# Second block of a two-layer token tower: four heads' outputs in one PSUM tile, and 16 overlapping steps per image

## The chip, the core and the metric

The program runs on one core of a Trainium2 chip. The metric is the device time of one launch in microseconds (us); lower is better. The engines are TensorE (PE: matmuls and transposes, with PEld for its weight loads), VectorE (DVE), ScalarE (ACT), GpSimd (POOL) and SyncE (SP, which starts the transfers). Each engine works through its own queue in order, and semaphores are the only thing that holds one engine back for another.

## What is computed

The whole program is a token mixer, an attention block with layer norm, a ternary feed-forward layer with layer norm, a second attention block with layer norm, and a mixture of experts. The change lies in the third stage, called Block01, which does the feed-forward layer and the second attention for 16 images of 256 tokens and 512 features:

```python
q_x = round(x / scale).clip(-128, 127) * scale          # scale: row maximum / 127
x2 = layernorm(x + q_x @ ternary(weight) + bias)
q, k, v = x2 @ Wq + bq, x2 @ Wk + bk, x2 @ Wv + bv      # 16 heads of 32, 4 groups of k and v
p = softmax(causal(rope(q) @ rope(k).T / sqrt(32)))
h3 = layernorm(x2 + concat_heads(p @ v) @ Wo)
```

## The kernel before

`block01` works on one image per **segment**. A segment holds the heads of image b, the front work of image b+1 (the stages whose names begin with `f_`: quantise, feed-forward, norm, q, k and v products, rotation, transposes) and the output product and norm of image b-1 (`g_`). Every engine's queue is written by the same function, `run_segment`, which walks through steps s = 0, 1, ... and calls for each step the head stages that the engine has, at a lag: scores `sc` (PE) and maxima `mx` (DVE) of head s, exponentials `ex` (ACT) of head s-1, transposes of the probabilities `pt` of head s-2 (PE transposes, ACT copies the rounded half `b_pTh`, DVE makes the remainder `b_pTl`), and the product with the values `pv` of head s-3 (PE). In the text, sc(s), mx(s) and so on are these stages for head s, and T is the moment at which PE starts the scores of a step.

After a head's `pv`, ACT copies its 32 output rows and its 32 rows of row sums out of PSUM (`read`, lag 4); v carries 32 columns of ones beside its 32 columns of values, so a `pv` has 64 weight columns. Once in four heads, DVE takes the reciprocal of 128x256 sums and POOL multiplies (`divide`), then ACT and POOL split the result into a rounded half and a remainder (`split`). The lag makes a segment 16 + 4 + 1 = 21 steps long: in the last five steps no new head is started, and the next segment starts with an empty pipeline. The table `BETWEEN` says at which step a front or output stage stands, the same step on all engines.

Where the engines meet: sc(s) waits for mx(s-2), `pt` on PE for `ex`, `pv` on PE for the remainder `b_pTl`. The front stages share two PSUM banks (`b_misc`) in turn: a stage on PE waits in `bank` until DVE has emptied the bank two uses ago, and the q, k and v products (`project`) wait until both halves of the transposed x have been split by ACT and DVE (`f_xT`). The scores of an image's first head wait until the last transposed q and k have been split (`f_hT`).

Of the kernel before, what the change touches and what calls it, by code (L numbers as in the profile page):

```python
# [1047 lines left out]
def run_segment(seg, h):  # L1048

    heads = 0 <= seg.b < B if isinstance(seg.b, int) else True  # L1050
    for s in range(NH1 + LAG + 1):
        for name, k in (("read", s - LAG), ("sc", s), ("mx", s), ("ex", s - 1), ("pt", s - 2), ("pv", s - 3)):
            if heads and name in h and 0 <= k < NH1:
                h[name](seg, k)
        if heads and "divide" in h and s >= LAG and (s - LAG) % 4 == 3:
            h["divide"](seg, (s - LAG) // 4)
        if heads and "split" in h and s > LAG and (s - LAG) % 4 == 0:
            h["split"](seg, (s - LAG) // 4 - 1)
        for name in BETWEEN.get(s, []):
# [3 lines left out]
            if stage in h:  # L1063
                h[stage](seg) if stage == name else h[stage](seg, int(name[-1]))


def all_segments(eng, h):
    run_segment(Segment(-1, "front", 1), h)
    run_segment(Segment(0, "front", 0), h)
    with eng.Fori(0, (B - 2) // 2) as i:  # L1070
        run_segment(Segment(i * 2 + 1, "all", 1), h)
        run_segment(Segment(i * 2 + 2, "all", 0), h)
    run_segment(Segment(B - 1, "back", 1), h)
    run_segment(Segment(B, "back", 0), h)
# [1318 lines left out]
```

## Time and profile before

| what | us |
|---|---|
| median of 3 runs (lowest, highest) | 3993.76 (3969.09, 3993.96) |
| the profiled execution, as timed | 3920.27 |
| its span from first to last instruction | 3918.4 |
| Block01 in it | 1860 to 2918 |

Times below are read from the profiled execution, in us from its start. "Granted clock" is the share of TensorE's full clock (2.4 GHz) that the chip gave it; it has two levels, 1.00 and 0.50 (1.2 GHz), and a figure between them is a mean over a stretch that holds both. A row's busy time counts overlapping matmuls once. A bracket at the end of a timeline row says how long the engine had been idle and which instruction let it go on.

### The profile page before, as it was taken

How to read it: one execution, taken by the hardware profiler on the slowest of the kernel's cores; microseconds unless marked ns; L12 is line 12 of the kernel's file. 1: busy time of each engine (PE TensorE's matmuls, PEld its weight loads, DVE VectorE, ACT ScalarE, POOL GpSimd, SP SyncE). 2: the span in 40 equal slices, each digit the busy share in tenths (PEclk: the TensorE clock that was granted, in tenths of full speed). 3: DMA queues.
4: the chain of work that ended last, by engine and by line, in shares of the span. 5: the costliest groups of instructions: out<-in, count | busy, mean ns of one | idle time of the engine just before them, and what ended most of it. 6: DMA issues, size and time to landing. Idle time of an engine off the chain costs nothing. (4 is left out here: it accounts for less than half of the span.)

```text
span 3918.4 us, 60095 instructions
## 1 busy us (share of the span) xinstructions
PE 3189.6 (81%) x18782; PEld 2723.1 (69%) x18798; DVE 2600.0 (66%) x6751; ACT 1683.3 (43%) x4404; POOL 998.8 (25%) x1259
## 2 busy tenths in 40 slices
PE   4759999999999999998689889888965398898840
PEld 4758888888888888887577677776752277777730
DVE  9966666666666666666567767777745246666645
ACT  5523333333333333333446665565643124444412
POOL 0003333333333333332122222222210602222235
PEclk9999999999999999999768888898857599999975
DMA  2230000000000000000100000000021003544536
GB/s 85 73 99 7 17 16 16 16 16 16 16 16 16 16 16 16 16 16 17 47 12 22 22 11 22 11 22 22 6 76 43 17 1 112 178 171 166 171 113 193
DMA packets 121347, 190.28 MB, mean 49 GB/s; under 512 B 74865, under 2 KB 77554, under 8 KB 115090
## 3 DMA queue, kind: packets, MB, share of 16 engines
q1 hardware_dynamic: 106642, 147.96, 11.3%
q0 software_dynamic: 14592, 41.04, 3.8%
q8 instruction: 43, 0.70, 0.1%
q14 instruction: 70, 0.57, 0.0%
HBM read 131.22 MB, written 57.75 MB: 48 GB/s over the span
## 5 line engine op out<-in xcount | busy, mean ns | idle before, releaser
L833 POOL TENSOR_TENSOR turn<-turn 128x256 f32<-128x256 f32 x272 | 198.6, 730 | 863.8 <-DVE turn L893 863.8
L771 ACT ACTIVATE qh<-turn 128x256 fp32r<-128x256 f32 x240 | 100.4, 418 | 515.8 <-POOL turn L833 515.8
L430 PE MATMUL proj<-xTh,wqh 128*128 128x256 f32 x1024 | 303.8, 297 | 0.0
L431 PE MATMUL proj<-xTl,wqh 128*128 128x256 f32 x1024 | 293.5, 287 | 0.0
L432 PE MATMUL proj<-xTh,wql 128*128 128x256 f32 x1024 | 293.2, 286 | 0.0
L430 PE MATMUL acc<-woh,oTh 128*128 128x512 f32 x512 | 224.7, 439 | 23.1 <-DVE oTl L966 18.8
L800 ACT ACTIVATE prob<-prob,mx 128x128 f32<-128x128 f32 (+1 forms) x512 | 226.2, 445 | 39.5 <-DVE mx L959 39.5
L1340 ACT ACTIVATE b_prob<-b_prob,b_mx 128x128 f32<-128x128 f32 (+1 forms) x512 | 202.4, 445 | 82.2 <-DVE b_mx L1516 78.9
L430 PE MATMUL b_sc<-b_kTh,b_qTh 32*128 32x256 f32 (+1 forms) x512 | 179.9, 361 | 50.7 <-DVE b_mx L1516 37.4
L838 POOL TENSOR_TENSOR ql<-turn,qh 128x256 fp32r<-128x256 f32 x240 | 176.6, 736 | 133.7 <-ACT qh L771 133.7
L420 PE MATMUL kps<-vv,s 128*128 128x64 f32 x512 | 136.2, 422 | 87.5 <-DVE s L296 46.1
L1523 DVE TENSOR_TENSOR b_pTl<-b_pTp,b_pTh 128x384 fp32r<-128x384 f32 x256 | 142.2, 556 | 93.8 <-ACT b_pTh L1347 93.4
L432 PE MATMUL acc<-woh,oTl 128*128 128x512 f32 x512 | 202.8, 396 | 0.0
L430 PE MATMUL e_gu<-e_xTh,e_wh 128*128 128x512 f32 x496 | 195.5, 394 | 8.4 <-issue 8.4
L432 PE MATMUL e_gu<-e_xTh,e_wl 128*128 128x512 f32 x496 | 195.0, 393 | 8.4 <-issue 8.4
L431 PE MATMUL acc<-wol,oTh 128*128 128x512 f32 x512 | 201.7, 394 | 0.0
L966 DVE TENSOR_TENSOR oTl<-oTp,oTh 128x256 fp32r<-128x256 f32 x256 | 108.4, 424 | 140.5 <-ACT oTh L795 138.8
L431 PE MATMUL e_gu<-e_xTl,e_wh 128*128 128x512 f32 x496 | 195.3, 394 | 7.8 <-issue 7.8
L431 PEld LDWEIGHTS proj<-xTl,wqh 128*128 128x128 f32 x1024 | 199.6, 195 | 0.6
L430 PEld LDWEIGHTS proj<-xTh,wqh 128*128 128x128 f32 x1024 | 199.3, 195 | 0.6
L432 PEld LDWEIGHTS proj<-xTh,wql 128*128 128x128 f32 x1024 | 199.2, 194 | 0.0
L430 PE MATMUL b_oTp<-b_pTh,b_vh 128*64 128x256 f32 (+1 forms) x512 | 161.6, 316 | 42.0 <-DVE b_pTl L1523 40.4
(371 smaller groups left out, 10549.5 us busy)
## 6 DMA issues: line engine op xcount, KB each, us to landing
e_wraw<-in_wexp SPq DMA_DIRECT2D x24, 1536.0 KB
ys<-e_yb SPq DMA_DIRECT2D x23, 1024.0 KB, 5.3
h<-kout SPq DMA_DIRECT2D x16, 512.0 KB, 3.9
xs<-h SPq DMA_DIRECT2D x32, 256.0 KB, 3.4
res<-h SPq DMA_DIRECT2D x32, 256.0 KB, 3.7
h<-res SPq DMA_DIRECT2D x16, 512.0 KB, 2.8
b_x<-h SPq DMA_DIRECT2D x16, 512.0 KB, 4.0
h<-b_y SPq DMA_DIRECT2D x16, 512.0 KB, 3.0
```

Of the source, the lines that this page charges most:

```text
L420: mm = pe.matmul(kps[chunk % 4][:, h, :], s1[chunk % S_BUFS][:, h], vv[n % 2][:, j * HC + h, :], start=True, stop=one)
L430: pe.matmul(out, lhs[0], rhs[0], start=start, stop=False)
L431: pe.matmul(out, lhs[0], rhs[1], start=False, stop=False)
L432: return pe.matmul(out, lhs[1], rhs[0], start=False, stop=stop)
L771: act.activation(q[h % 2][0][:, :], products(NKV + h)[0], ACT.Copy).then_inc(rope_hi, 1)
L800: ins = act.activation(prob[h % 2][:, a:b], prob[h % 2][:, a:b], ACT.Exp, bias=mx[:, h % 2, t:t + 1], scale=-1.0, accum_out=sums[:, h % 2, ...
L833: pool.tensor_tensor(a, a, b, ALU.add).then_inc(rope_sum, 1)
L838: pool.tensor_tensor(lo, products(r)[0], hi.bitcast(F32), ALU.subtract).then_inc(rope_lo, 1)
L966: dve.tensor_tensor(oT[1][:, :], oTp[:, 0:S], oT[0][:, :].bitcast(F32), ALU.subtract)\
L1340: ins = act.activation(prob[s % 4][:, a:b], prob[s % 4][:, a:b], ACT.Exp, bias=mx[:, s % 4, t:t + 1], scale=-1.0)
L1523: dve.tensor_tensor(pT[s % 2][1][:, :], pTp[s % 2][:, 0:3 * P], pT[s % 2][0][:, :].bitcast(F32), ALU.subtract).then_inc(pt_lo, 1)
```

## The change

- **Output path.** The ones beside the values go; v is now one row of 608 columns per tile that holds zeros but for the values, and a `pv` takes 128 of its columns, cut so that the head's 32 values stand at its own place and zeros elsewhere. Four heads of a group accumulate in one PSUM tile `oTp[g % 2]`. The row sums come from `ex` (`accum_out`). Per group, DVE inverts 128x8 sums (`invert`), ACT widens them to 128x256 (`widen`), PE transposes those twice into the other half of the same PSUM tile (`spread`), ACT copies that (`read`), and DVE multiplies (`divide`). The copies per head and the multiply on POOL go.
- **Steps.** A segment has 16 steps. Stages whose lag reaches past the end are done in the first steps of the next segment, so heads follow each other without a break from image to image.
- **Places of the other stages.** `BETWEEN` becomes `PLAN`, with a place for each engine. On PE a front stage mostly stands one step ahead of the same stage on DVE.
- **A buffer.** The feed-forward result before its norm gets its own tile `b_z`.

```diff
-BETWEEN = {1: ["f_quant"], 2: ["g_out0", "g_out1"], 3: ["f_qT"], 4: ["g_norm", "f_ffn"], 6: ["f_norm"],
-           7: ["f_xT"], 8: ["f_q0"], 9: ["f_kv0"], 12: ["f_q1"], 13: ["f_kv1"], 15: ["f_hT0"], 17: ["f_hT1"]}
-LAG = 4
+PLAN = {
+    "pe": {1: ["f_qT"], 3: ["f_ffn"], 5: ["g_out0"], 6: ["g_out1"], 8: ["f_xT"], 9: ["f_q0"], 10: ["f_kv0"],
+           11: ["f_q1"], 12: ["f_kv1"], 13: ["f_hT0"], 14: ["f_hT1"]},
+    "act": {9: ["f_xT"], 11: ["f_kv0"], 13: ["f_kv1"], 14: ["f_hT0"], 15: ["f_hT1"]},
+    "pool": {0: ["f_quant"], 5: ["f_norm"], 8: ["g_norm"], 10: ["f_q0"], 11: ["f_kv0"], 12: ["f_q1"],
+             13: ["f_kv1"]},
+    "dve": {0: ["f_quant"], 2: ["f_qT"], 4: ["f_ffn"], 6: ["g_out0"], 7: ["g_out1", "f_norm"], 8: ["g_norm"],
+            9: ["f_xT"], 10: ["f_q0"], 11: ["f_kv0"], 12: ["f_q1"], 13: ["f_kv1"], 14: ["f_hT0"], 15: ["f_hT1"]},
+}
+HEAD_LAGS = {"sc": 0, "mx": 0, "ex": 1, "pt": 2, "pv": 3}
+GROUP_LAGS = {"invert": 5, "widen": 5, "spread": 6, "read": 6, "divide": 7, "split": 8}
...
-    for s in range(NH1 + LAG + 1):
...
+    for s in range(NH1):
+        for name, lag in HEAD_LAGS.items():
+            at, k = (seg, s - lag) if s >= lag else (seg.before(), s - lag + NH1)
+            if name in h and present(at.b):
+                h[name](at, k)
+        for name, lag in GROUP_LAGS.items():
+            at, k = (seg, s - lag) if s >= lag else (seg.before(), s - lag + NH1)
+            if name in h and present(at.b) and k % G1 == 0:
+                h[name](at, k // G1)
...
             def pv(seg, s):
                 pe.wait_ge(pt_lo, seg.b * NH1 + (s + 3))
...
-                mm3(pe, o[0:2 * HD1, 0:S], [x[:, 0, g, :] for x in vs], [x[:, 0:S] for x in p], True, False)
-                mm3(pe, o[0:2 * HD1, P:S], [x[:, 1, g, :] for x in vs], [x[:, S:3 * P] for x in p], False, True)\
-                    .then_inc(pv_ready, 1)
+                g, r = s // 4, s % 4
+                if r == 0:
+                    pe.wait_ge(divided, seg.b * G1 + (g + 1))
+                p, o = pT[s % 2], oTp[g % 2]
+                for t, (first, keys) in enumerate(((0, slice(0, S)), (P, slice(S, 3 * P)))):
+                    cols = slice(g * P + 3 * HD1 - r * HD1, g * P + 3 * HD1 - r * HD1 + P)
+                    for n, (a, b) in enumerate(((0, 0), (0, 1), (1, 0))):
+                        mm = pe.matmul(o[:, first:S], v[seg.parity][a][:, t, cols], p[b][:, keys],
+                                       start=r == 0 and t == 0 and n == 0, stop=r == 3 and t == 1 and n == 2)
+                mm.then_inc(pv_ready, 1)
+
+            def spread(seg, g):
+                pe.wait_ge(widened, seg.b * G1 + (g + 1))
+                for t in range(ST):
+                    mm = pe.transpose(oTp[g % 2][:, S + t * P:S + (t + 1) * P],
+                                      wide[:, g % 2, t, :], ident[:, :])
+                mm.then_inc(o_whole, 1)
...
+            def widen(seg, g):
+                act.wait_ge(inverted, seg.b * G1 + (g + 1))
...
+            def read(seg, g):
+                act.wait_ge(o_whole, seg.b * G1 + (g + 2))
+                act.activation(spreads[:, g % 2, :], oTp[g % 2][:, S:2 * S], ACT.Copy).then_inc(spread_read, 1)
...
             def divide(seg, g):
-                dve.wait_ge(o_read, seg.b * NH1 + (4 * g + 6))
-                dve.reciprocal(sums[:, g % 2, :], sums[:, g % 2, :]).then_inc(inverted, 1)
+                dve.wait_ge(spread_read, seg.b * G1 + (g + 1))
+                dve.wait_ge(ot_lo, seg.b * G1 + (g + 1))
+                dve.tensor_tensor(on[:, g, :], oTp[g % 2][:, 0:S], spreads[:, g % 2, :], ALU.mult)\
+                   .then_inc(divided, 1)
```

Two places in the queues, each of the loop's first image. The first is ACT's queue where it copies the transposed x (`b_xTh`, stage `f_xT`), in the kernel before; `b_prob2` holds head 6, `b_pTh1` belongs to head 5.

```order
L1340 ACTIVATE b_prob2<-b_prob2,b_mx 128x128
L1340 ACTIVATE b_prob2<-b_prob2,b_mx 128x256
L1345 REGISTER_ALU
L1347 ACTIVATE b_pTh1<-b_pTp1 128x384
L1319 REGISTER_ALU
L1320 ACTIVATE b_xTh<-b_misc0 128x4x128
L1319 REGISTER_ALU
L1320 ACTIVATE b_xTh<-b_misc1 128x4x128
```

It stands in step 7 on PE, ACT and DVE, and PE's first q product (`f_q0`) in step 8. The same place of the changed kernel (`b_prob0` is head 8, `b_pTh1` head 7, `b_wide` the widened inverse sums of group 1):

```order
L1377 ACTIVATE b_prob0,b_sums<-b_prob0,b_mx 128x128
L1377 ACTIVATE b_prob0,b_sums<-b_prob0,b_mx 128x256
L1383 REGISTER_ALU
L1385 ACTIVATE b_pTh1<-b_pTp1 128x384
L1389 ACTIVATE b_wide<-b_inv 128x256
L1356 REGISTER_ALU
L1357 ACTIVATE b_xTh<-b_misc0 128x4x128
L1356 REGISTER_ALU
L1357 ACTIVATE b_xTh<-b_misc1 128x4x128
```

PE now transposes x in step 8; the copies have moved to step 9, behind the copy for head 7 and a new `widen`, and PE's first q product stands in step 9 as well.

The second place is DVE's queue at the end of an image, where it splits the transposed q and k (`b_qTl`, `b_kTl`, stages `f_hT0` and `f_hT1`), in the kernel before:

```order
L1528 RECIPROCAL b_sums<-b_sums 128x256
L1469 REGISTER_ALU
L1473 TENSOR_TENSOR b_qTl0<-b_misc0,b_qTh0 128x4x128
L1469 REGISTER_ALU
L1473 TENSOR_TENSOR b_kTl0<-b_misc1,b_kTh0 128x4x128
L1523 TENSOR_TENSOR b_pTl0<-b_pTp0,b_pTh0 128x384
L1523 TENSOR_TENSOR b_pTl1<-b_pTp1,b_pTh1 128x384
L1469 REGISTER_ALU
L1473 TENSOR_TENSOR b_qTl0<-b_misc0,b_qTh0 128x4x128
L1469 REGISTER_ALU
L1473 TENSOR_TENSOR b_kTl0<-b_misc1,b_kTh0 128x4x128
L1528 RECIPROCAL b_sums<-b_sums 128x256
```

The same place of the changed kernel, from the k half of `f_hT0` on (`b_prob3` holds head 15, `b_pTl1` belongs to head 13, `b_on` is the divided output of group 2):

```order
L1508 TENSOR_TENSOR b_kTl0<-b_misc1,b_kTh0 128x4x128
L1551 ISA b_prob3,b_mx<-b_sc1,b_mask 128x128
L1551 ISA b_mx 128x1
L1551 ISA b_prob3,b_mx<-b_sc1,b_mask 128x256
L1551 ISA b_mx 128x1
L1558 TENSOR_TENSOR b_pTl1<-b_pTp1,b_pTh1 128x384
L1569 REGISTER_ALU
L1571 TENSOR_TENSOR b_on<-b_oTp0,b_spreads 128x256
L1504 REGISTER_ALU
L1508 TENSOR_TENSOR b_qTl0<-b_misc0,b_qTh0 128x4x128
L1504 REGISTER_ALU
L1508 TENSOR_TENSOR b_kTl0<-b_misc1,b_kTh0 128x4x128
```

Before, two steps with remainders alone lay between the two splits, after the last maxima; now the second split comes one step after the first, behind the maxima and the remainder of a full step, and the next row on this engine is the maxima of the next image's head 0.

## Rows read from the trace of the kernel before

**Rows 1.** Timeline of SP: store of an image's result; start, duration, instruction
```profile
2058.52 0.40 SPq L1187 DMA_DIRECT2D h<-b_y  x1
...
2800.95 114.65 SPq L1187 DMA_DIRECT2D h<-b_y  x3
```

**Rows 2.** Stretches of 2303 to 2370: length, busy time (instructions), granted clock, DMA
```profile
2305.20:2318.80 13.60, 13.60 (x52) 11.03 (x51) 7.42 (x18) 7.00 (x18) 1.45 (x2) 0.50 0.00 1
...
2342.70:2346.10 3.40, 2.87 (x17) 2.68 (x15) 1.94 (x3) 2.36 (x6) 0.00 (x0) 0.50 0.00 0
...
2349.50:2356.40 6.90, 5.74 (x18) 4.74 (x19) 5.77 (x20) 3.01 (x8) 3.04 (x2) 0.51 0.01 2
```

**Rows 3.** Timeline of PE: two idle times and what ended them
```profile
2304.48 0.33 PE L430 MATMUL b_oTp<-b_pTh,b_vh 128*64 128x256 f32 x1 [1.32 <-DVE b_pTl L1523]
...
2350.66 0.47 PE L430 MATMUL b_sc<-b_kTh,b_qTh 32*128 32x128 f32 x1 [3.38 <-DVE b_mx L1516]
```

**Rows 4.** Timeline of PE at granted clock 1.00
```profile
2329.62 0.40 PE L1243 MATMUL b_misc<-b_wq,b_xTh 128*128 128x512 f32 x1
2329.86 0.39 PE L1243 MATMUL b_misc<-b_wq,b_xTl 128*128 128x512 f32 x1
...
2333.52 0.32 PE L430 MATMUL b_sc<-b_kTh,b_qTh 32*128 32x128 f32 x1
...
2334.41 0.55 PE L1275 MATMUL b_pTp<-b_ident,b_prob 128*128 128x128 f32 x3
...
2335.20 0.22 PE L431 MATMUL b_oTp<-b_pTl,b_vh 128*64 128x128 f32 x1
2335.26 0.22 PE L432 MATMUL b_oTp<-b_pTh,b_vl 128*64 128x128 f32 x1
2335.41 0.32 PE L430 MATMUL b_sc<-b_kTh,b_qTh 32*128 32x128 f32 x1
2335.57 0.27 PE L431 MATMUL b_sc<-b_kTl,b_qTh 32*128 32x128 f32 x1
2335.69 0.27 PE L432 MATMUL b_sc<-b_kTh,b_qTl 32*128 32x128 f32 x1
```

**Rows 5.** Timeline of PE at granted clock 0.50: one head's step, from its scores on
```profile
2310.24 0.47 PE L430 MATMUL b_sc<-b_kTh,b_qTh 32*128 32x128 f32 x1
...
2313.61 0.79 PE L1240 MATMUL b_misc<-b_bqkv,b_onesr 1*128 1x512 f32 x1
```

**Rows 6.** Groups by line and shape, 2303 to 2431: busy us, mean ns | idle before
```profile
L1523 DVE TENSOR_TENSOR b_pTl<-b_pTp,b_pTh 128x384 fp32r<-128x384 f32 x32 | 17.8, 555 | 11.6 <-ACT b_pTh L1347 11.6
...
L1347 ACT ACTIVATE b_pTh<-b_pTp 128x384 fp32r<-128x384 f32 x32 | 15.7, 491 | 22.8 <-PE b_pTp L1275 22.1
...
L1528 DVE RECIPROCAL b_sums<-b_sums 128x256 f32<-128x256 f32 x8 | 14.0, 1746 | 1.7 <-ACT b_sums L1356 1.7
...
L1473 DVE TENSOR_TENSOR b_xTl<-b_misc,b_xTh 128x512 fp32r<-128x512 f32 x4 | 2.6, 660 | 0.1
...
L1320 ACT ACTIVATE b_xTh<-b_misc 128x512 fp32r<-128x512 f32 x4 | 2.4, 597 | 3.2 <-PE b_misc L1233 3.2
...
L1454 DVE TENSOR_SCALAR b_x<-b_x,b_mv 128x512 f32<-128x512 f32 x4 | 2.0, 540 | 0.0
```

**Rows 7.** Timeline of DVE: quantising, first and last; output addition and statistics, first and last
```profile
2351.08 1.22 DVE L1424 TENSOR_REDUCE b_am<-b_x 128x2 f32<-128x1024 f32 x1
...
2354.16 0.69 DVE L1431 TENSOR_SCALAR b_qb<-b_qf 128x1024 bf16<-128x1024 f32 x1
...
2358.43 0.69 DVE L1534 TENSOR_TENSOR b_y<-b_misc,b_x 128x512 f32<-128x512 f32 x1 [1.17 <-PE b_misc L1291]
...
2360.87 0.17 DVE L1449 TENSOR_SCALAR b_mv<-b_mv 128x2 f32<-128x2 f32 x1
```

**Rows 8.** Timeline of DVE: a k and v tile's rotation and split, first and last
```profile
1897.29 0.22 DVE L1488 TENSOR_TENSOR b_tk<-b_misc,b_rope 128x64 f32<-128x64 f32 x1 [0.45 <-ACT b_vh L1326]
...
1897.76 0.28 DVE L1473 TENSOR_TENSOR b_vl<-b_misc,b_vh 128x128 fp32r<-128x128 f32 x1
```

More of the change, by code:

```diff
@@ L1035, in __init__, with before @@
             self.mod = self.unit0 % BANKS
+    def before(self):
+        return Segment(self.b - 1, "front" if isinstance(self.b, int) and self.b == 1 else "all", 1 - self.parity)
     def unit(self, name):
@@ L1045, in hi, with run_segment, present @@
         return self.hi0 + (HIS.index(name) + 1)
-def run_segment(seg, h):
-    heads = 0 <= seg.b < B if isinstance(seg.b, int) else True
-    for s in range(NH1 + LAG + 1):
[L1052 to L1059, printed above, removed]
+def run_segment(seg, plan, h):
+    def present(b):
+        return not isinstance(b, int) or 0 <= b < B
+    for s in range(NH1):
[7 more added lines that the diff above has]
+                h[name](at, k // G1)
+        for name in plan.get(s, []):
             if name[0] == "g" and seg.kind == "front" or name[0] == "f" and seg.kind == "back":
@@ L1062, in run_segment, with all_segments @@
             stage = name.rstrip("01")
[L1063 to L1069, printed above, removed]
+            h[stage](seg) if stage == name else h[stage](seg, int(name[-1]))
+def all_segments(eng, plan, h):
+    run_segment(Segment(-1, "front", 1), plan, h)
+    run_segment(Segment(0, "front", 0), plan, h)
     with eng.Fori(0, (B - 2) // 2) as i:
[L1071 to L1074, printed above, removed]
+        run_segment(Segment(i * 2 + 1, "all", 1), plan, h)
+        run_segment(Segment(i * 2 + 2, "all", 0), plan, h)
+    run_segment(Segment(B - 1, "back", 1), plan, h)
+    run_segment(Segment(B, "back", 0), plan, h)
 def block01(nc, fw_in, fb_in, wq_in, wkv_in, wo_in, bias_in, rope_in, mask_in, ident_in, identb_in, h1, h3):
@@ L1362, in split @@
                 act.activation(oT[0][:, g, :], on[:, g, :], ACT.Copy).then_inc(ot_hi, 1)
-            all_segments(act, {"f_xT": f_xT, "f_kv": f_kv, "f_hT": f_hT, "ex": ex, "pt": pt, "read": read,
-                               "split": split})
+            all_segments(act, PLAN["act"], {"f_xT": f_xT, "f_kv": f_kv, "f_hT": f_hT, "ex": ex, "pt": pt, "widen": widen,
+                               "read": read, "split": split})
         @block.gpsimd
         def _(pool):
+            pool.sem_inc(ot_lo, G1)
             pool.memset(nhalf[:, :], -0.5)
@@ L1501, in f_kv @@
                 turn(misc[seg.bank(f"kv{t}")][:, 0:P], t, tk, G1)
[L1502 removed]
+                vv = [values(x, t) for x in v[1 - seg.parity]]
                 lo(seg, f"kv{t}", f"v{t}", vv[1], vv[0], P, P)
@@ L1538, in g_out @@
                     stats(1, seg.b, y)
-            all_segments(dve, {"f_quant": f_quant, "f_qT": f_qT, "f_ffn": f_ffn,
-                               "f_norm": lambda seg: norm(0, seg.b + 2, x2[1 - seg.parity], x2_done), "f_xT": f_xT,
-                               "f_q": f_q, "f_kv": f_kv, "f_hT": f_hT, "mx": maxima, "pt": pt, "divide": divide,
-                               "g_out": g_out, "g_norm": lambda seg: norm(1, seg.b, y, y_done)})
+            all_segments(dve, PLAN["dve"], {"f_quant": f_quant, "f_qT": f_qT, "f_ffn": f_ffn,
+                               "f_norm": lambda seg: norm(0, seg.b + 2, z, x2[1 - seg.parity], x2_done), "f_xT": f_xT,
+                               "f_q": f_q, "f_kv": f_kv, "f_hT": f_hT, "mx": maxima, "pt": pt, "invert": invert,
+                               "divide": divide, "g_out": g_out, "g_norm": lambda seg: norm(1, seg.b, y, y, y_done)})
 E, F, TOPK = 8, 256, 2
```

76 lines of the change are left out of this document (40 added, 36 removed).

## Prediction

> **What bounds the kernel now.** I read the stores of the results first, which give the time per image, then the granted clock by stretches, then PE's queue one instruction at a time, with what ended its idle times; last, the groups by line for what one instruction costs.
>
> From the second image to the fourteenth, the results leave at 2058.5 and 2800.95 [rows 1]: 742.4 us for 12 images, 61.9 us each. PE is the engine that is nearly always busy, but its speed changes: in the 67 us from 2303 to 2370 it had the lower level in 13.6, 3.4 and 6.9 us [rows 2], 23.9 us in all. The falls come behind idle times. One of 1.32 us ended at 2304.48 (PE waits for `b_pTl`, since DVE is held up by the feed-forward addition and its statistics) [rows 3], and the low stretch of 13.6 us began at 2305.2. One of 3.38 us, in the change of images (PE waits for `b_mx`), ended at 2350.66 [rows 3], inside the low stretch that began at 2349.5 [rows 2]. So an image's time has three parts: PE's work, PE's idle time, and what the work loses at the lower level.
>
> PE's work at the upper level: a head's step starts at 2333.52 and the next at 2335.41, 1.89 us, its transposes 0.89 us in [rows 4]; 16 heads are 30.2 us. The rest I build from counts and spacings: 34 products of 512 columns at 0.24 us (8.2), 8 in bf16 at no more than that (taken as 1.6), 18 of 256 columns and 24 transposes at the 0.12 us of 128-column weights [rows 4] (5.0), and about 1.7 for the small transposes and the changes between blocks, an estimate: 16.5. Together 46.7 us. With 1.4 us for the wait at `b_pTl` and about 6 for the change of images (the 3.38 us, and smaller ones around it), an image without any fall would take 54 us. At the lower level a head's step is 3.37 us [rows 5], 1.78 times as long; all of the work would be 83, with some 6 us of waits 89. The 61.9 us lie 0.23 of the way from 54 to 89: 0.23 of the work is done at the lower level.
>
> **What the change adds and removes.** *PE.* The value products get 128 weight columns instead of 64. Those with 128 moving columns start 0.06 us apart now, while the scores, which have 128 weight columns, start 0.12 apart [rows 4]; with 256 moving columns the spacing is that of the scores already. So three matmuls per head cost 0.053 us more: 0.16 per head, and a step becomes 2.05 us, 16 steps 32.8. Eight transposes per image for `spread` add 0.9, so the rest is 17.4. PE's work rises from 46.7 to **50.2 us** (90.5 at the lower level).
>
> *DVE and ACT* do less. DVE loses four reciprocals of 1.746 us [rows 6] and gains four of 128x8 and four multiplies of 128x256, at most the 0.555 us of `b_pTl`'s 128x384 each. ACT loses two copies per head and gains two per group, at most the 0.491 us of `b_pTh` each [rows 6], and the reads of the row sums; POOL loses a multiply per group. None of this shortens an image by itself, since PE sets its time; it counts where PE waits.
>
> *The change of images* goes, with its 6 us of idle time. So does the wait of 1.32 us: the feed-forward addition stands on DVE in step 4, and PE has the two output products (3.8 us) in steps 5 and 6 to do meanwhile.
>
> *What is late next.* The places in PLAN. PE starts a step's scores at T, the transposes at T + 0.89, and they last 0.55 [rows 4]; ACT's copy takes 0.49 and DVE's remainder 0.56 [rows 6]. So DVE takes up a step's inserted stage at T + 2.5 at the earliest, and only in that step's place in its queue, since its maxima need this step's scores. PE at the upper level has done the three head stages at T + 2.05. Every stage that PE needs back within the same step or the next is therefore paid for by an idle PE. I walked through the queues of one image of the loop, and six places stay, with everything PE still has queued (all heads behind) held up:
>
> 1. Quantising: DVE in step 0, 3.77 us [rows 7], ready at 6.27; PE's `f_qT` in step 1 comes up at 2 x 2.05 = 4.1. PE waits 2.2.
> 2. `f_norm`: DVE in step 7 does `divide` (0.45), the second output addition and statistics (2.61) [rows 7] and the norm (two times 0.54, pipelined 1.0) [rows 6], ready at 6.56; PE's `f_xT` in step 8 comes up at 4.1. PE waits 2.45.
> 3. The split of x: in step 9 on ACT and DVE, and `f_q0` in step 9 on PE. Invert (0.2), widen (0.45), two copies of 0.60, the last split 0.66 [rows 6]: ready at 5.0, PE comes up at 2.05. It waits 2.95.
> 4. The second k and v tile: step 13 on ACT, DVE and PE. Invert and widen 0.65, a copy of v (0.28, as the split), rotation and split 0.75 [rows 8]: the bank is free at 4.2; PE, after four of its eight transposes, is there at 2.5. It waits 1.7.
> 5. `f_hT0` in step 14 on DVE, `f_hT1` in step 14 on PE, in the same banks: `spread` at 2.3, `read` 0.45, copy 0.60, split 0.66, ready at 4.0; with the k half PE waits 1.85.
> 6. `f_hT1` in step 15 on DVE and the next image's first scores: `divide` 0.45, two splits of 0.66, ready at 4.3 against 2.05. PE waits 2.2.
>
> Together 13.35 us. The pieces without a row (invert, widen, read, divide) are bounded by 0.1 and 0.56 us each; there are seven on these paths, so the sum lies between 12 and 15. An image without any fall takes 50.2 + 13.4 = **63.6 us**, more than the 61.9 of now with all its falls. At the lower level PE's own work covers more of these waits (its step is 3.7 us, which alone does away with the first and nearly with the second); some 7 us stay, and an image takes 97.5.
>
> *The clock.* So the question is what share of the work is done at the lower level. Now there are two or three idle places in an image, and 0.23. Then there would be six, each longer than the 1.32 us behind which the clock fell [rows 3], in two clusters: 2 and 3 within 9 us, and 4, 5, 6 and 1 within 20 us. I take the low stretches as about 11 us behind the first cluster (until a q product has run) and 20 to 26 behind the second, like the 6.9 to 13.6 us of now [rows 2] but held down by the next wait. That is 31 to 37 us at 0.50, some 0.32 of the work. An image takes 63.6 + 0.32 x (97.5 - 63.6) = **74.5 us**, 12.6 more than now. The Trainium skill (TensorE: Matmul & The Clock Gate, "Why this matters for your kernels") puts the danger for the clock at idle gaps longer than any of the six; by that rule nothing would fall, which is the first rival, and the 1.32 us of the trace speaks against it.
>
> **The sum.** The 14 images of the loop: 14 x 12.6 = 176 us. The first image, in a segment without output part, has five of the six waits and loses its own change of images: 8. The eight zero fills of 608 columns at the start, ahead of PE's first matmul, take about 0.7 us each where copies of a fifth of that stood: 4. The last segments, without front work, meet none of the waits and lose the drain once as now: 0. In all 188 us on the profiled execution's own 3920.27, 4108. The runs' median is 73.5 above that execution; I take this difference as untouched: 3993.76 + 188 = **4182 us**.
>
> **Rivals.**
> - *The clock holds* (less than 0.15 of the work at the lower level). Six waits, no or few falls: 63.6 us, 14 x 1.7 + 1 + 4 = 29, about 4023; up to 4090 with a few falls. For it: wider weights in the value products, and dense work of 17 us between the clusters. Against it: [rows 3]. Chance 0.16.
> - *The clock stays down* (over 0.6 of the work). The low stretches join; 84 us and more, above 4320. Now some stay 13.6 us [rows 2] though PE is wholly busy in them, so it can happen. Chance 0.06.
> - *Faster: the queues run dense.* The two places where the clock falls now are gone. If the waits in PE's queue came to less than 61.9 - 50.2 = 11.7 us at the upper level, an image would be shorter than now; that is the point from which it decides. With half of my waits (6.7) and the clock up, 57 us, 15 x -5 + 4: 3923; with none, 3822. For it: DVE's and ACT's load falls, so they could be further ahead than I count. Against it: nothing on DVE can precede the scores of its own step, and number 3 alone rests on five instructions in a row. Chance 0.11.
> - *No change*, a cancelling of the two: within 1%, chance 0.05 beside the low end of the first rival.
>
> The forecast (69 to 84 us an image) has the rest, 0.62. The range takes the held clock's lower edge and stops short of joined low stretches: **4015 to 4320**. About 1% is what can be told from no change here (the three runs lie 0.6% apart): faster by more 0.12, within it 0.07, slower 0.81.
>
> **What would show it.** In the profile after: stores some 74 us apart; PE's idle time ended by `b_qb` or its `q_done`, `b_x2`, `b_xTl`, the split of v, and the splits of q and k, 14 times each; `b_x`'s transposes followed by 2 to 3 us of idle PE ahead of the first q product; no idle time of 1.3 us at `b_pTl` in steps 4 to 6; value products of 128 moving columns 0.11 us apart; a lower granted clock in Block01's slices than now. The forecast is wrong if the idle times are there but the clock stays at 1.00, or if PE's waits are under 12 us an image.

## The result and the profile after

The changed kernel took 4220.46 us (median of 10 runs, 4209.95 to 4231.04), the kernel before, run beside it, 3980.81 us (10 runs, 3912.37 to 3995.03). The ratio is 1.0725, with a 95% interval from 1.0676 to 1.0774: slower by some 7%. The ratio leaves out runs that form a slower group of their own (3992 to 3995 us in five of the ten runs of the kernel before, 3893 us in two of the four runs of e9 below), which is why it is above the quotient of the two medians, 1.060. The forecast was 4182 with a range of 4015 to 4320, 1.047 of the 3993.76 that it started from. The profiled execution took 4224.91 us, with a span of 4223.1.

Nearly all of it is lost in Block01. The stores of the results, in SP's timeline, answer to [rows 1]; the start is the first column.

```profile
2027.54 0.40 SPq L1212 DMA_DIRECT2D h<-b_y  x1
2109.78 0.40 SPq L1212 DMA_DIRECT2D h<-b_y  x1
...
3092.93 120.97 SPq L1212 DMA_DIRECT2D h<-b_y  x3
```

From the first of these to the last are 13 images in 1065.4 us, 81.95 us each. In the kernel before the same 13 took 818.4, 62.95 each (the first of them, 76 us long, stands ahead of [rows 1]).

PE's waits in 11 images of the loop: who waits in which line, for whom, us in total, times, longest.

```profile
PE b_misc L1266 <- DVE b_xTl L1508: 26.0, 11, 2.4
PE b_misc L1259 <- DVE b_x L1490: 25.9, 11, 2.4
PE b_misc L1284 <- DVE b_qTl L1508: 18.6, 11, 1.7
PE b_sc L430 <- DVE b_kTl L1508: 18.0, 11, 1.7
PE b_misc L1284 <- DVE b_vl L1508: 17.4, 11, 1.6
PE b_misc L1243 <- DVE b_qb L1467: 15.1, 11, 1.4
...
PE b_oTp L1313 <- DVE b_pTl L1558: 0.9, 5, 0.2
```

These are the six waits of the prediction, each once per image: the split of x ahead of `f_q0`, the norm ahead of `f_xT`, the split of q, the last split ahead of the next image's scores, the second v, and the quantising; 121.0 us in 11 images, 11.0 us each. Both idle times of [rows 3] are gone: there is no wait for `b_mx`, and the one for `b_pTl` has shrunk to 0.9 us in all 11 images together.

The granted clock of one image and a little before it answers to [rows 2]. Columns: stretch, its length, PE's busy time and instructions, granted clock, share of the DMA engines, GB/s.

```profile
2590.00:2595.00 5.00, 4.83 (x32) 1.00 0.00 0
2595.00:2600.00 5.00, 2.64 (x20) 0.92 0.00 0
2600.00:2605.00 5.00, 5.00 (x23) 0.50 0.47 151
2605.00:2607.50 2.50, 0.14 (x1) 0.50 0.31 118
2607.50:2612.50 5.00, 4.99 (x12) 0.50 0.00 0
2612.50:2622.50 10.00, 10.00 (x41) 0.50 0.00 0
2622.50:2626.00 3.50, 3.50 (x9) 0.50 0.00 0
2626.00:2628.00 2.00, 2.00 (x14) 0.87 0.00 0
2628.00:2634.00 6.00, 4.46 (x34) 1.00 0.00 0
2634.00:2639.50 5.50, 3.77 (x27) 1.00 0.00 0
2639.50:2641.50 2.00, 2.00 (x12) 0.67 0.00 0
2641.50:2662.50 21.00, 17.68 (x80) 0.50 0.01 2
2662.50:2665.00 2.50, 2.50 (x9) 0.69 0.00 0
2665.00:2679.00 14.00, 13.94 (x93) 1.00 0.00 0
```

There are two low stretches per image. The first begins about 2599.2, at the end of the wait for the norm, and lasts till about 2626.5, as `f_q1` ends: 27 us. The wait ahead of `f_q0` (2605.1 to 2607.5) and `f_q0` itself (2607.5 to 2612) lie within it. The second goes from 2640.2, among the waits for the splits of q and k, to 2664.0, in the feed-forward products: 24 us. Together they are 51 of the 82 us.

And the page's row of the clock over the whole span, in 40 slices (before, the slices from the twentieth on read 768888898857):

```profile
PEclk9999999999999999986767667676766779999975
```

### The profile page after: what moved, and what is told of

Same layout as the page of the kernel before. It is cut to its first block and busy times, and to the rows that moved or that the text cites. A ratio compares the mean times of both kernels' runs of the same rounds, so it can differ in the third digit from the quotient of the medians.

```text
span 4223.1 us, 60489 instructions
## 1 busy us (share of the span) xinstructions
PE 3425.4 (81%) x18910; PEld 2910.9 (69%) x18926; DVE 2532.1 (60%) x6815; ACT 1561.8 (37%) x4532; POOL 955.1 (23%) x1195
## 5 line engine op out<-in xcount | busy, mean ns | idle before, releaser
L1551 DVE CUSTOM_DVE_ANT_0 b_prob<-b_sc,b_mask 128x128 f32<-128x128 f32 (+1 forms) x512 | 162.0, 354 | 508.6 <-PE b_sc L432 504.6
L1385 ACT ACTIVATE b_pTh<-b_pTp 128x384 fp32r<-128x384 f32 x256 | 125.2, 489 | 615.9 <-PE b_pTp L1301 615.9
L1377 ACT ACTIVATE b_prob<-b_prob,b_mx 128x128 f32<-128x128 f32 (+1 forms) x512 | 226.8, 448 | 44.3 <-DVE b_mx L1551 44.3
L430 PE MATMUL b_sc<-b_kTh,b_qTh 32*128 32x128 f32 (+1 forms) x512 | 209.1, 409 | 25.9 <-DVE b_kTl L1508 25.9
```

The lines of the kernel that those rows point to most:

```text
L430: pe.matmul(out, lhs[0], rhs[0], start=start, stop=False)
L1377: ins = act.activation(prob[s % 4][:, a:b], prob[s % 4][:, a:b], ACT.Exp, bias=mx[:, s % 4, t:t + 1], scale=-1.0, accum_out=sums[:, seg.pa ...
L1385: act.activation(pT[s % 2][0][:, :], pTp[s % 2][:, 0:3 * P], ACT.Copy).then_inc(pt_hi, 1)
L1551: ins = dve.tensor_tensor_reduce(out=prob[s % 4][:, a:b], in0=sc[s % 2][:, a:b], in1=mask[:, 2 * P - (b - a):2 * P], scale=-SCALE, scalar=BIG,
```

## Experiments

The theory: the six waits are the loss, and most of it not as idle time but by the lower clock that follows them. Its rivals were that a wait costs only itself, that the new output path or the narrow products of the heads keep the clock down, and that DVE has no room for its work. The column per image is the mean time between stores over 13 images of the profiled execution, in us; the next two are PE's busy and idle time in it, the last the granted clock.

| kernel | median us (lowest, highest) | ratio to before, 95% interval | per image | busy | idle | clock in these |
|---|---|---|---|---|---|---|
| before | 3980.81 (3912, 3995) | 1 | 62.95 | 55.8 | 7.1 | 0.84 |
| changed | 4220.46 (4210, 4231) | 1.0725 (1.0676, 1.0774) | 81.95 | 70.6 | 11.3 | 0.69 |
| e1_same_step | 3925.81 (3913, 3941) | 1.0019 (0.9993, 1.0046) | 64.6 | 60.9 | 3.7 | 0.81 |
| e2_filled_waits | 4021.88 (4002, 4029) | 1.0264 (1.0234, 1.0295) | 67.7 | 62.8 | 4.9 | 0.96 |
| e3_old_steps | 3906.76 (3873, 3927) | 0.9948 (0.9901, 0.9995) | 62.2 | 57.7 | 4.6 | 0.85 |
| e4_x_split_early | 4116.95 (4114, 4120) | 1.0502 (1.0474, 1.053) | 75.2 | 66.2 | 9.0 | 0.73 |
| e5_second_cluster | 4044.37 (4041, 4083) | 1.0295 (1.0205, 1.0385) | 74.7 | 67.0 | 7.7 | 0.73 |
| e6_no_loop | 3886.04 (3872, 3907) | 0.989 (0.9846, 0.9933) | 59.8 | 55.6 | 4.1 | 0.89 |
| e7_spread_vector | 3778.67 (3778, 3780) | 0.9622 (0.9539, 0.9706) | 54.0 | 52.7 | 1.4 | 0.94 |
| e8_spread_no_loop | 3732.67 (3730, 3750) | 0.9517 (0.9424, 0.9611) | 50.5 | 49.7 | 0.8 | 1.00 |
| e9_x_split_late | 3843.45 (3793, 3894) | none | 54.6 | 51.2 | 3.4 | 0.97 |
| e10_last_split_late | 3892.32 (3883, 3899) | 0.9873 (0.9815, 0.9932) | 61.4 | 58.7 | 2.7 | 0.83 |

The ratios are to runs of the kernel before on the same chip as the experiment; their medians were 3984 (e1 to e4), 3952 (e5 to e8) and 3944 us (e9, e10). The columns of e9, and what is said of it, are of its profiled execution, 3793.36 us.

**e1_same_step**: the changed kernel, with only the table of places altered so that ACT, DVE and POOL do a stage in the step in which PE does it.

```diff
-    "pe": {1: ["f_qT"], 3: ["f_ffn"], 5: ["g_out0"], 6: ["g_out1"], 8: ["f_xT"], 9: ["f_q0"], 10: ["f_kv0"],
+    "pe": {2: ["f_qT"], 4: ["f_ffn"], 5: ["g_out0"], 6: ["g_out1"], 8: ["f_xT"], 9: ["f_q0"], 10: ["f_kv0"],
-    "act": {9: ["f_xT"], 11: ["f_kv0"], 13: ["f_kv1"], 14: ["f_hT0"], 15: ["f_hT1"]},
+    "act": {8: ["f_xT"], 10: ["f_kv0"], 12: ["f_kv1"], 13: ["f_hT0"], 14: ["f_hT1"]},
...
-    "dve": {0: ["f_quant"], 2: ["f_qT"], 4: ["f_ffn"], 6: ["g_out0"], 7: ["g_out1", "f_norm"], 8: ["g_norm"],
-            9: ["f_xT"], 10: ["f_q0"], 11: ["f_kv0"], 12: ["f_q1"], 13: ["f_kv1"], 14: ["f_hT0"], 15: ["f_hT1"]},
+    "dve": {0: ["f_quant"], 2: ["f_qT"], 4: ["f_ffn"], 5: ["g_out0"], 6: ["g_out1"], 7: ["f_norm"],
+            8: ["f_xT"], 9: ["f_q0", "g_norm"], 10: ["f_kv0"], 11: ["f_q1"], 12: ["f_kv1"], 13: ["f_hT0"],
+            14: ["f_hT1"]},
```

> The changed kernel with other places in PLAN alone: ACT, DVE and POOL do a front stage in the step in which PE has it (splits of x, q, k and v one step earlier), PE's transposes of the quantised rows and its feed-forward product come one step later, and the norm of x comes in step 7 with the second output addition in step 6. No instruction is added or removed. Theory A (six short waits on PE, and the clock that falls behind them): the waits go from 11.0 us per image to 2 to 3, the loss to the lower level from 19 us to some 5, so 54 to 60 us per image instead of 82, and 3830 to 3930 us in all, faster than before. Theory B (the output path itself costs: wider value products, the chain invert, widen, spread, read, divide): the places hardly matter, over 4150 us. Theory C (the waits cost only their own length, the clock would fall anyway): 82 - 8.5 = 73 us per image, about 4095 us.

Measured: 3925.81 us, the upper edge of A; but an image takes 64.6 us, where A had 54 to 60, and the kernel is no faster than the one before, as A expected. The whole loss is in the places. One large wait per image is left, this one in DVE's head stages behind the quantising. In PE's timeline, from two neighbouring images (start, duration, instruction, idle time and what ended it):

```profile
2347.30 0.58 PE L1314 MATMUL b_oTp<-b_pTh,b_vh 128*128 128x256 f32 x1 [1.41 <-DVE b_pTl L1559]
...
2416.04 0.58 PE L1314 MATMUL b_oTp<-b_pTh,b_vh 128*128 128x256 f32 x1 [3.02 <-DVE b_pTl L1559]
```

**e2_filled_waits**: at the six places PE does 41 products of 512 columns per image while it waits, into a free score bank that nobody reads.

```diff
+            def fill(seg, s, n):
+                pe.wait_ge(mx_ready, seg.b * NH1 + (s + 1))
+                for _ in range(n):
+                    pe.matmul(sc[s % 2][:, :], wo[:, 0, 0:P], wo[:, 1, :], start=True, stop=True)
...
             def f_xT(seg):
+                fill(seg, 9, 9)
                 pe.wait_ge(x2_done, seg.b + 2)
```

> The changed kernel with idle work on PE: ahead of each of the six waits 5 to 9 products of 512 columns (41 per image, 9.8 us at the upper level, 17.5 at the lower) into a score bank that is free there; their results are overwritten and never read. Every wait stays where it is. Theory A: the clock has no idle time behind which to fall, the loss of some 19 us goes to under 5, 64 to 68 us per image, 3980 to 4035 us in all although work is added. Theory C (waits alone): nothing is won, and where the clock is low the added products last longer than the wait they fill: 4220 to 4320 us. Theory B: as C.

Measured: 4021.88 us, as A has it. Nothing comes to PE any earlier and it has more to do, yet the kernel is 199 us faster; what changed is the clock, 0.96 in place of 0.69. So most of the loss is clock. Whether the idle time brought it down or the wide products hold it up, this run alone does not tell apart; e8 below, with no idle time and none of these products, does.

**e3_old_steps**: the new output path in the 21 steps and the table `BETWEEN` of the kernel before.

```diff
+BETWEEN = {1: ["f_quant"], 2: ["g_out0", "g_out1"], 3: ["f_qT"], 4: ["g_norm", "f_ffn"], 6: ["f_norm"],
+           7: ["f_xT"], 8: ["f_q0"], 9: ["f_kv0"], 12: ["f_q1"], 13: ["f_kv1"], 15: ["f_hT0"], 17: ["f_hT1"]}
+PLAN = {"pe": BETWEEN, "act": BETWEEN, "pool": BETWEEN, "dve": BETWEEN}
...
-    for s in range(NH1):
+    for s in range(NH1 + 5):
```

> The output path of the changed kernel (four heads per PSUM tile, sums from the exponentials, the chain per group) in the steps of the kernel before: 21 per image with the break between images, and the front stages at the places of BETWEEN. Theory A: the path adds 3.5 us of work at the upper level and takes two reciprocals of 1.75 us out of the break; 61 to 66 us per image, 3960 to 4050 us, within 2% of before. Theory B: the loss is in the path, over 4150 us.

Measured: 3906.76 us, below A's range. So the path costs nothing in sum, though I had counted 2.6 us per image for its 128 weight columns: PE's busy time is 1.9 us longer than before, its idle time 2.5 us shorter. The loss belongs to the steps and places.

**e4_x_split_early**: on ACT and DVE, `f_xT` one step earlier, `g_norm` one later; one of the six waits goes.

```diff
-    "act": {9: ["f_xT"], 11: ["f_kv0"], 13: ["f_kv1"], 14: ["f_hT0"], 15: ["f_hT1"]},
+    "act": {8: ["f_xT"], 11: ["f_kv0"], 13: ["f_kv1"], 14: ["f_hT0"], 15: ["f_hT1"]},
...
-    "dve": {0: ["f_quant"], 2: ["f_qT"], 4: ["f_ffn"], 6: ["g_out0"], 7: ["g_out1", "f_norm"], 8: ["g_norm"],
-            9: ["f_xT"], 10: ["f_q0"], 11: ["f_kv0"], 12: ["f_q1"], 13: ["f_kv1"], 14: ["f_hT0"], 15: ["f_hT1"]},
+    "dve": {0: ["f_quant"], 2: ["f_qT"], 4: ["f_ffn"], 6: ["g_out0"], 7: ["g_out1", "f_norm"], 8: ["f_xT"],
+            9: ["g_norm"], 10: ["f_q0"], 11: ["f_kv0"], 12: ["f_q1"], 13: ["f_kv1"], 14: ["f_hT0"], 15: ["f_hT1"]},
```

> The changed kernel with one stage moved: ACT and DVE split x in step 8, in which PE transposes it, instead of step 9 (the norm of the result goes from 8 to 9 on DVE in exchange). Only the wait of 2.4 us ahead of the first q product goes. Theory A: the wait of 2.4 us one step earlier still takes the clock down, so the gain is that wait and perhaps a part of the low stretch behind it, 2.4 to 8 us per image: 4105 to 4185 us. Theory C: 2.4 us per image, 4185 us. Theory B: 4220 us.

Measured: 4116.95 us, as A has it: 103 us for a wait that itself is 36 us in 15 images. The windows of one image, as above, show where the rest comes from:

```profile
2612.00:2616.00 4.00, 1.90 (x9) 0.71 0.00 0
2616.00:2619.50 3.50, 3.50 (x16) 0.50 0.00 0
2619.50:2624.00 4.50, 4.50 (x10) 0.51 0.53 165
2624.00:2628.00 4.00, 4.00 (x30) 1.00 0.20 77
```

The first low stretch now begins about 2613.7 and ends at 2624, as `f_q0` ends (its first product starts at 2619.58): 10 us in place of 27, in each of the 13 images (the second is longer instead, 31 us in place of 24). In the changed kernel, with the wait in front of it, the same `f_q0` did not bring the clock back: 0.50 from 2607.50 to 2612.50 and beyond.

**e5_second_cluster**: the second group of four waits taken away by places, the two x waits left.

```diff
-    "pe": {1: ["f_qT"], 3: ["f_ffn"], 5: ["g_out0"], 6: ["g_out1"], 8: ["f_xT"], 9: ["f_q0"], 10: ["f_kv0"],
+    "pe": {2: ["f_qT"], 3: ["f_ffn"], 5: ["g_out0"], 6: ["g_out1"], 8: ["f_xT"], 9: ["f_q0"], 10: ["f_kv0"],
...
-    "act": {9: ["f_xT"], 11: ["f_kv0"], 13: ["f_kv1"], 14: ["f_hT0"], 15: ["f_hT1"]},
+    "act": {9: ["f_xT"], 10: ["f_kv0"], 12: ["f_kv1"], 13: ["f_hT0"], 14: ["f_hT1"]},
...
-            9: ["f_xT"], 10: ["f_q0"], 11: ["f_kv0"], 12: ["f_q1"], 13: ["f_kv1"], 14: ["f_hT0"], 15: ["f_hT1"]},
+            9: ["f_xT"], 10: ["f_q0", "f_kv0"], 11: ["f_q1"], 12: ["f_kv1"], 13: ["f_hT0"], 14: ["f_hT1"]},
```

> The changed kernel with VectorE and ScalarE doing the work on k, v, q and their transposes in the same step in which TensorE makes the products, and TensorE's f_qT one step later; g_out, f_norm and f_xT stay as changed. Of the six waits, four go (1.4, 1.6, 1.7 and 1.7 us per image in the trace of the changed kernel), two of 2.4 us stay. A (idle time costs itself and as much again or more in time at the lower clock; between the changed kernel, 11 us idle and 82 us per image, and the first experiment, about 3 us and 65 us, one us of idle costs 2.1 us): 6.3 us less idle make 13 us less per image, 3990 to 4080 us. B (a wait costs only itself): 6.3 us in 15 images, 94 us, about 4125 us. C (only the pair of 2.4 us waits holds the clock down): 4125 to 4190 us.

Measured: 4044.37 us, inside A. The four waits went, but a new one at `b_pTl` came up in the image's first steps, up to 3.1 us long, so that idle time fell by 3.6 us per image and not by 6.3. The profiled run is the longest of the five (4082.66; the others lie at 4041 to 4045), and its images differ (65.7 to 78.6 us). Both x waits stand in each of them, 2.4 us long as in the changed kernel, but the low stretch around them lasts some 10 us in one image, 14 in three, 27 in two and 37 in seven. Three of them, in windows (length, PE's busy time and instructions, granted clock, DMA share, GB/s):

```profile
2082.50:2092.50 10.00, 7.64 (x26) 0.50 0.32 107
2093.00:2100.00 7.00, 7.00 (x47) 1.00 0.00 0
2147.50:2174.50 27.00, 24.64 (x83) 0.50 0.12 39
...
2506.00:2543.00 37.00, 34.64 (x126) 0.50 0.08 28
```

In the first of these the clock is back as `f_q0` ends (it starts at 2089.11), with the second wait ahead of it as in the others. So the two waits alone do not fix how long the stretch lasts.

**e6_no_loop**: e1 with `for i in range(7)` in place of the hardware loop over pairs of images.

```diff
-    with eng.Fori(0, (B - 2) // 2) as i:
+    for i in range((B - 2) // 2):
```

> The first experiment (all engines in one step) with its loop over pairs of images written out. In its trace VectorE does nothing for 2.7 us at the start of every second image, where its loop turns, and TensorE then waits 1.4 us for it; in the images between, TensorE waits 3.0 us for VectorE's quantising in step 0. A (both kinds of image fall to the lower clock by their own wait, so taking away one of them changes the one kind into the other): 3890 to 3930 us, no gain of more than 1%. B (the loop's turn is what is left): half the images at some 53 us in place of 65, about 3835 us. C (code that is not looped has to be loaded and holds the engines up): over 3950 us.

Measured: 3886.04 us, 5 us less per image and 4 us below A's interval. As A has it, the wait of 3.0 us at `b_pTl` now stands in every image; but the images, 64 to 65 us in e1, now take 59.2 and 60.2. The trace shows where the clock (0.89) is better: 11 of the 13 images of e1 have a second low stretch, of 10 us in most, behind two idle times of 0.58 and 0.41 us in steps 7 and 8 (2376.05 to 2377.94, the clock low from 2377.8 to 2388.0); at the same place e6 has 0.48 and 0.34 us in most images and no fall in any. Why the one pair brings the clock down and the other does not stays open.

**e7_spread_vector**: e1 with DVE's long pieces cut up. Quantising becomes `f_quant` (maxima), `f_scale` and `f_pack` in steps 0, 1 and 2; the statistics of the output's first tile stand ahead of the second addition, the rest in `g_stat`.

```diff
-    "dve": {0: ["f_quant"], 2: ["f_qT"], 4: ["f_ffn"], 5: ["g_out0"], 6: ["g_out1"], 7: ["f_norm"],
-            8: ["f_xT"], 9: ["f_q0", "g_norm"], 10: ["f_kv0"], 11: ["f_q1"], 12: ["f_kv1"], 13: ["f_hT0"],
+    "dve": {0: ["f_quant"], 1: ["f_scale"], 2: ["f_pack"], 3: ["f_qT"], 4: ["f_ffn"], 5: ["g_out0"], 6: ["g_out1"],
+            7: ["f_norm"], 8: ["g_stat", "f_xT"], 9: ["g_norm", "f_q0"], 10: ["f_kv0"], 11: ["f_q1"], 12: ["f_kv1"],
...
-    "pe": {2: ["f_qT"], 4: ["f_ffn"], 5: ["g_out0"], 6: ["g_out1"], 8: ["f_xT"], 9: ["f_q0"], 10: ["f_kv0"],
+    "pe": {3: ["f_qT"], 4: ["f_ffn"], 5: ["g_out0"], 6: ["g_out1"], 8: ["f_xT"], 9: ["f_q0"], 10: ["f_kv0"],
```

> The first experiment with VectorE's two long pieces cut up: quantising in steps 0, 1 and 2 (TensorE's f_qT in step 3), the statistics of the output behind each addition and in step 8, g_norm ahead of f_q0. The loop over pairs stays. A (waits of 1.4 to 3 us at TensorE bring the clock down, and a wait that is gone leaves the image at the upper level): images without the loop's turn at 52 to 55 us in place of 65, those with it as now at 62 to 66; 3810 to 3870 us. B (the clock falls for another reason, such as the narrow products of the heads): 3900 to 3930 us. C (VectorE has no room: its work is now late elsewhere): 3930 to 4000 us.

Measured: 3778.67 us, below A's range, and so are its images: 50.5 to 50.7 us without the loop's turn (A: 52 to 55) and 55.7 to 58.9 with it (A: 62 to 66). Two neighbours, the windows from store to store (length, then busy time and instructions of PE, PEld, DVE, ACT, POOL; granted clock, DMA share, GB/s):

```profile
2211.03:2261.68 50.65, 49.75 (x340) 41.28 (x341) 39.22 (x135) 29.41 (x101) 11.74 (x11) 1.00 0.06 21
2261.68:2319.87 58.19, 56.05 (x340) 45.72 (x341) 39.59 (x135) 29.59 (x101) 11.72 (x11) 0.88 0.05 19
```

The first meets no wait of over 0.6 us and keeps the clock. The second contains the loop's turn, where PE waits once for 1.2 to 1.4 us, and takes 7.5 us more, 6.3 of them busy time.

**e8_spread_no_loop**: e7 and e6 together.

> The spreading of VectorE's work and the written-out loop together, on the first experiment. A (no wait of over 1 us left at TensorE): all 13 images at 52 to 55 us, 11 us less than in the first experiment, 3750 to 3800 us, faster than the kernel before by 4 to 6%. B (the clock falls all the same): 3890 to 3930 us. C (code loading takes back the gain): over 3850 us with waits at the engines' start of an image.

Measured: 3732.67 us, faster than the kernel before by 4.8% (interval 3.9 to 5.8) and than the changed one by 11.6%, and below A's range. PE's waits in 11 images:

```profile
PE b_misc L1267 <- DVE b_xTl L1518: 4.4, 11, 0.5
PE b_oTp L1314 <- DVE b_pTl L1568: 3.8, 11, 0.3
```

And the window of one of these images, with the columns as for e7:

```profile
2192.32:2242.79 50.47, 49.67 (x341) 41.21 (x341) 39.20 (x135) 29.53 (x101) 11.74 (x11) 1.00 0.07 22
```

PE is busy in 49.67 of 50.47 us, at the upper level throughout: the same work as in the changed kernel, which took 70.6 us for it.

**e9_x_split_late** and **e10_last_split_late**: e8 with one of the six waits put back, in two places that differ in what follows.

```diff
-    "act": {8: ["f_xT"], 10: ["f_kv0"], 12: ["f_kv1"], 13: ["f_hT0"], 14: ["f_hT1"]},
+    "act": {9: ["f_xT"], 10: ["f_kv0"], 12: ["f_kv1"], 13: ["f_hT0"], 14: ["f_hT1"]},
...
-            7: ["f_norm"], 8: ["g_stat", "f_xT"], 9: ["g_norm", "f_q0"], 10: ["f_kv0"], 11: ["f_q1"], 12: ["f_kv1"],
+            7: ["f_norm"], 8: ["g_stat"], 9: ["f_xT", "g_norm", "f_q0"], 10: ["f_kv0"], 11: ["f_q1"], 12: ["f_kv1"],
```

> The eighth experiment (no wait of over 0.5 us, clock at 1.00, 50.5 us per image, 3733 us) with one wait of the changed kernel put back: the split of x on ScalarE and VectorE one step later, so that TensorE waits some 2.4 us ahead of f_q0. It asks what ends a low stretch. A (as the prediction had it, the clock returns when a q product has run; f_q0 follows the wait at once): 2.4 us and some 4 us of low clock, about 56 us per image, 3790 to 3830 us. B (as the trace of the changed kernel reads, a stretch outlasts f_q0 and goes on to f_q1, some 11 to 16 us): 2.4 us and 5 to 7 us, 58 to 60 us per image, 3840 to 3880 us. C (a wait costs only itself): 53 us, 3765 to 3775 us.

```diff
-    "act": {8: ["f_xT"], 10: ["f_kv0"], 12: ["f_kv1"], 13: ["f_hT0"], 14: ["f_hT1"]},
+    "act": {8: ["f_xT"], 10: ["f_kv0"], 12: ["f_kv1"], 13: ["f_hT0"], 15: ["f_hT1"]},
...
-            13: ["f_hT0"], 14: ["f_hT1"]},
+            13: ["f_hT0"], 15: ["f_hT1"]},
```

> The eighth experiment with another of the six waits put back: the last split of q and k on ScalarE and VectorE in step 15 in place of 14, so that TensorE waits some 1.6 us ahead of the next image's first scores, behind which only heads stand until the feed-forward products of step 4. A (the clock stays down until wide products have run): 1.6 us and 0.44 of a low stretch of about 16 us, 59 us per image, 3840 to 3880 us. B (a short wait alone, without another near it, costs a stretch of 3 to 7 us as the shortest ones of the kernel before): 1.6 us and 1.5 to 3 us, 54 to 55 us, 3780 to 3810 us. C (it costs only itself): 52 us, 3750 to 3765 us.

Measured: e9 4.1 us more per image than e8 (54.6 us), of which 1.5 are busy time: nearest to A by its time, 3793, and by the low stretch, though its image is shorter than the 56 us of A. e10 takes 10.9 us more, above all three (A's range ends at 3880). The end of e9's wait in PE's timeline:

```profile
2270.79 0.47 PE L1267 MATMUL b_misc<-b_bqkv,b_onesr 1*128 1x512 f32 x1 [3.00 <-DVE b_xTl L1518]
```

The low stretch behind it, in windows of 1 us (PE's busy time and instructions, granted clock, DMA share, GB/s):

```profile
2270.50:2271.50 1.00, 0.71 (x2) 1.00 0.00 0
2271.50:2272.50 1.00, 1.00 (x4) 0.51 0.08 16
...
2274.50:2275.50 1.00, 1.00 (x7) 0.78 0.74 252
2275.50:2276.50 1.00, 1.00 (x10) 1.00 0.69 266
```

The end of e10's wait, in PE's timeline:

```profile
2269.80 0.42 PE L430 MATMUL b_sc<-b_kTh,b_qTh 32*128 32x128 f32 x1 [2.07 <-DVE b_kTl L1518]
```

And the low stretch behind that, by windows with the same columns:

```profile
2269.50:2270.50 1.00, 0.70 (x4) 0.69 0.00 0
...
2280.00:2289.50 9.50, 9.26 (x45) 0.50 0.01 2
2289.50:2290.50 1.00, 1.00 (x4) 0.57 0.00 0
2290.50:2291.50 1.00, 1.00 (x6) 1.00 0.00 0
```

The longer wait, 3.00 us, with the nine products of `f_q0` behind it, is followed by 3.4 us at 0.50, and the clock is back as `f_q0` ends. The shorter one, 2.07 us, with only heads and small transposes behind it, is followed by some 20 us, although PE is busy without a break but for 0.24 us, and the clock comes back in the feed-forward products. What stands ahead of both waits is alike, heads and transposes. The images of e9 take 54.5 to 54.6 us, those of e10 59.6 to 63.9, so the order holds in every one. So between these two, a wait's cost is set by what stands behind it more than by its length.

## Why the prediction was right, and where it missed

- **PE's work**, 46.7 to 50.2 us at the upper level: e8 shows 49.7 for the changed kernel (a head's step is 2.01 us, from 2607.67 to 2609.68 in e4, against 2.05). That of the kernel before has not been seen without falls.
- **DVE and ACT do less**: DVE 45.4 to 41.3 us per image, ACT 37.2 to 29.4 (590.32, 536.43, 483.18 and 381.56 us in 13 images). Right, and of no use while the places make PE wait.
- **The change of images and the old wait** are gone, as said.
- **The six waits** all came, at the places named and behind the instructions named, and no other of over 0.25 us. Their sizes were 1.4, 2.4, 2.4, 1.6, 1.7 and 1.6 us in the prediction's order, against 2.2, 2.45, 2.95, 1.7, 1.85 and 2.2: 11.0 in place of 13.35. That is below the lower bound of 12, and waits under 12 us were one of the prediction's own signs that it is wrong: the sign came, and the list was too long by a sixth. The two largest misses are 1 and 6. Both lie within the second low stretch, where PE's own steps are longer and cover more, which the prediction had said of the low level but had left out of the list. Of that level it had also said that the first wait is gone there; 1.4 us of it stayed, since the quantising took 4.9 us (2648.41 to 2653.32) and not the 3.77 of [rows 7]. One small instruction makes the difference; the last section has it.
- **The clock** is the step that failed in size. The prediction put the first low stretch at "about 11 us behind the first cluster (until a q product has run)"; it was 27. The second, "20 to 26", was 24. So the share of work at the lower level was not 0.32: with 49.7 us of work and 70.6 busy, at 1.78 times the duration in [rows 4, 5], it is (70.6 - 49.7) / 0.78 = 26.8 us, or 0.54. e4 shows where it went wrong: with the norm's wait alone the stretch does last 10 us and ends with `f_q0`, in every image; with the second wait of 2.4 us between the fall and `f_q0` it goes on to `f_q1`, in every image of the changed kernel. I had taken the two as one cluster and priced it by its end, as though the waits inside it cost nothing but themselves. That the second wait must carry the stretch on is not shown: in e5 four of 13 stretches with both waits end with `f_q0` all the same, and what decides stays open.
- **The sum.** An image was to take 50.2 us of work, 13.4 of waits and 10.9 for the clock, 74.5 in all; measured are 49.7, 11.3 and 20.9 (70.6 busy less 49.7), 81.9. So the term for the clock is about half of what it came to. By the factor of 1.78 the 90.5 us of work at the lower level should be 89.4, some 5 us in the whole sum. In the profiled executions the span grew by 304.7 us, where the prediction had 188. Of it, 247 are the 13 intervals (19.0 us each; the 12.6 was counted from the 61.9 us of the last 12, and by those it is 20.1), 45 lie ahead of the first store shown (against 12 and a part of the fourteenth image), 6 in the last segments and 6 behind them. The 4 us for the zero fills had no row behind them; ACT's eight fills take 4.9 us, its eight copies of before 1.7. The part ahead of the first store holds the same waits in the first images and a later place of the store, step 8 in place of 4; I did not separate them.
- **The median** came out within 1% all the same, and that is luck, since a second error worked the other way. I added the 73.5 us between the profile and the median of the kernel before as untouched; the changed kernel has no such difference, its median lies 4.5 us below its profile. So the sum was 117 us short and 78 too long, which leaves 39.
- **The rivals.** "Faster: the queues run dense" was the right mechanism in the wrong table: with the places of e8, and its loop written out, the queues do run dense, and the time is 3733. Its argument against, that nothing on DVE can precede the scores of its own step, holds; e7 answers it by giving each step a piece that fits. "The clock stays down", with a chance of 0.06, was to begin at 0.6 of the work; the 0.54 measured lies nearer to it than to the 0.32 of the forecast.

The Trainium skill (TensorE: Matmul & The Clock Gate, "Why this matters for your kernels") puts the danger for the clock at idle gaps longer than the 2.07 us of e10. Here the clock fell behind that gap in every image of e10, behind gaps of 1.2 to 1.4 us in e7, and behind the pair of 0.58 and 0.41 us in e1; the measurement decides. The first rival, which has the clock up behind all six waits as that rule would, falls by the 0.69 of the changed kernel.

## What to carry to other kernels

When an engine with two clock levels is the bound, price each wait in its queue by what stands behind it: here a wait of 2 us ahead of narrow products cost 11 us, one of 3 us ahead of wide ones cost 4, and in the changed kernel a second wait within a low stretch went with a stretch 17 us longer. Such a price is no constant, as the images of e5 show; measure it. When stages are placed by step, give each step pieces on the other engines that fit into its slack, and have the consumer a step behind the producer, not the producer a step behind the request. A change that loses by its places can be a good change: the same output path and the same 16 steps were 3.8% faster than the kernel before once the stages had other places and DVE's long pieces were cut (e7), and 4.8% with the loop written out as well (e8).

## What was not expected of the hardware

**A small instruction of DVE waits for POOL.** In e1, DVE's `b_am` of 128x2 took 1.70 us, against 0.17 in the image before, and it ended as POOL's addition did (2410.60 + 2.36 = 2412.96). DVE's timeline:

```profile
2411.28 1.70 DVE L1462 TENSOR_SCALAR b_am<-b_am 128x2 f32<-128x2 f32 x1
```

And POOL's:

```profile
2410.60 2.36 POOL L1416 TENSOR_TENSOR b_xb<-b_x,b_fbias 128x1024 f32<-128x1024 f32 x1
```

It is so in the changed kernel too, in each of the 11 images of the loop that were read for the waits: 1.70 us, ending within 0.03 us of POOL's addition. DVE and POOL ahead of one of the waits for the quantising:

```profile
2649.65 1.70 DVE L1461 TENSOR_SCALAR b_am<-b_am 128x2 f32<-128x2 f32 x1
...
2648.97 2.35 POOL L1415 TENSOR_TENSOR b_xb<-b_x,b_fbias 128x1024 f32<-128x1024 f32 x1
```

That is 1.5 us above 0.17, and PE's wait for the quantising is 1.4: as an estimate from these two, without the hold the first of the six waits would be gone. The row from which the prediction read the quantising has 0.54 us for the same instruction. So it is not semaphores alone that hold one engine back for another here, as the first section has it.

The reduction just ahead of it, 1.21 us, ran beside the same addition unhindered. The Trainium skill (SBUF — State Buffer, "Terms") says that DVE and GpSimd arbitrate for one port pair, which is held for a full instruction while the loser is blocked; the end of the small instruction with POOL's agrees. In e1 this is, by the same difference, 1.5 of the 3.02 us that PE waits in such images; in e8 the small instruction stands a step later and takes 0.38 us.

**The loop's turn.** In e1 DVE does nothing for 2.5 to 2.7 us in every second image, at the start of a segment, with its scores long done; in e7 PE's only wait of over 0.6 us (1.34 in the image read) is there, and with the loop written out (e6, e8) DVE's idle time of that length is gone. That it is the turn of DVE's loop follows from these two; what the engine does in that time no row shows.
